# Attention: the sums of squares for the RMS norm computed as rows, copied out by ScalarE and turned by TensorE

### What is the reference?

```python
def rmsnorm(x, scale, eps=1e-08):
    norm = jnp.sqrt(jnp.sum(x * x, axis=-1, keepdims=True)) / x.shape[-1] ** 0.5
    return scale * (x / (norm + eps))
...
q = xq @ Wq.T
k = xk @ Wk.T
...
q = jnp.exp(rmsnorm(q, rms_scale))
k = jnp.exp(rmsnorm(k, rms_scale))
```

### What does the change do?

The 16 products with the squares loaded become four products with 32 columns of ones loaded and 512 squares passing. Each of the four writes its own 32 partitions of bank 6, so the sums lie there as four rows, each repeated 32 times. ScalarE copies the bank into the first half of `z`, after `keep_left`. In step 2, after that step's scores and state products, TensorE turns the four 128x128 pieces into bank 7, and VectorE reads 16 columns of it with a stride. `mean_square` waits for these transposes, and no longer for the products.

```diff
+                def keep_sums(b):
+                    act.wait_ge(S["ss"], b + 1)
+                    nc.scalar.copy(z[:, 0:HALF], PS[:, 6, :]).then_inc(S["sums"], 1)
...
                             if k_ == 1:
                                 keep_left(b + 1)
+                                keep_sums(b + 1)
...
                 keep_left(0)
+                keep_sums(0)
...
                 def squares(b):
                     pe.wait_ge(S["projc"], 4 * b + 4)
-                    for j in range(2):
-                        for t in range(TILES):
-                            n = 8 * j + t
-                            ins = mm(PS[:, 6, n:n + P], sq[j][:, P * t:P * t + P], k["ones"][:, :],
-                                     start=True, stop=True, skip_group_check=True)
+                    for g in range(4):
+                        ins = mm(PS[DH * g:DH * g + DH, 6, :], k["ones"][:, 0:DH], sq[g // 2][:, HALF * (g % 2):HALF * (g % 2) + HALF],
+                                 start=True, stop=True, skip_group_check=True)
                     ins.then_inc(S["ss"], 1)
+
+                def turn_sums(b):
+                    pe.wait_ge(S["sums"], b + 1)
+                    for t in range(4):
+                        ins = nc.tensor.transpose(PS[:, 7, P * t:P * t + P], z[:, P * t:P * t + P], k["ident"][:, :])
+                    ins.then_inc(S["sst"], 1)
...
                         if k_ in (4, 6) and not last:
                             roots(b + 1, k_ // 2 - 2, False)
+                        if k_ == 2 and not last:
+                            turn_sums(b + 1)
                         if k_:
                             values(k_ - 1)
...
                 squares(0)
+                turn_sums(0)
                 roots(0, 0, True)
...
                 def mean_square(b):
-                    dve.wait_ge(S["ss"], b + 1)
-                    TS(ssv[:, :], PS[:, 6, 0:16], 1.0 / D, None, ALU.mult).then_inc(S["ssv"], 1)
+                    dve.wait_ge(S["sst"], b + 1)
+                    TS(ssv[:, :].rearrange("p (g t) -> p g t", t=4), PS[:, 7, :].rearrange("p (t g c) -> p g t c", t=4, g=4)[:, :, :, 0], 1.0 / D, None, ALU.mult).then_inc(S["ssv"], 1)
```

More of the change, by code:

```diff
@@ L526, in attention @@
         S = {n: m.sem(n) for n in (
-            "in lam knear actK ready shift xn res turned hs diff mix proj projc xvc ss ssv root rms rb qn exp "
+            "in lam knear actK ready shift xn res turned hs diff mix proj projc xvc ss sums sst ssv root rms rb qn exp "
             "v vT g vc01 vc23 vc4 kt u Zs rzb nearp nearc vsb vTsb gsb vcsb ktsb qk kend qc qin near1 near23 um state rz rg "
```

### What did one profiled run look like?

How to read it: one execution, slowest core, us unless ns; L and a number is a source line. 1 busy time by engine, 2 the same in 40 slices (tenths; PEclk the granted TensorE clock), 3 DMA queues, 4 the chain that set the end, 5 groups by cost and what they waited for, 6 DMA issues and landing times. The chain is left out here.

```text
span 1490.1 us, 25683 instructions
## 1 busy us (share of the span) xinstructions
PE 1272.2 (85%) x9480; PEld 1003.0 (67%) x9480; DVE 1008.2 (68%) x2244; ACT 652.7 (44%) x1207; POOL 379.3 (25%) x271
## 2 busy tenths in 40 slices
PE   7459899899999969997799959999834999995998
PEld 6337677677677746773699947787634888873554
DVE  5646877787877746536799985785136498766554
ACT  4456666765675424432899703223200100113444
POOL 0031331331331200000000048888731144220111
PEclk9779999999999969998655559899976999997999
DMA  4000000000000001114100013335462000000111
GB/s 148 17 0 1 2 2 0 0 0 0 0 0 0 1 20 29 37 36 128 11 0 0 0 46 57 71 54 162 77 130 87 1 1 1 0 0 8 36 34 37
DMA packets 60297, 45.91 MB, mean 31 GB/s; under 512 B 13811, under 2 KB 54726, under 8 KB 59206
## 3 DMA queue, kind: packets, MB, share of 16 engines
q1 hardware_dynamic: 48512, 36.33, 8.0%
q0 software_dynamic: 11264, 8.66, 4.1%
q10 hardware_dynamic: 454, 0.01, 0.0%
HBM read 27.94 MB, written 17.04 MB: 30 GB/s over the span
## 5 line engine op out<-in xcount | busy, mean ns | idle before, releaser
L1577 POOL DMA_INDIRECT ex_sel<-rows,moe_lists x64 | 73.4, 1147 | 335.4 <-DVE moe_lists L1612 316.5
L1365 PE MATMUL banks<-moe_W,all_LM 128*128 (+1 forms) x512 | 117.2, 424 | 13.0 <-DVE all_LM L1462 13.0
L1365 PEld LDWEIGHTS banks<-moe_W,all_LM 128*128 128x128 f32 x512 | 112.3, 332 | 14.4 <-issue 10.4
L1504 POOL DMA_INDIRECT acc<-moe_y,moe_lists x64 | 107.4, 1678 | 24.6 <-issue 18.6
L2475 ACT COPY all_HX<-banks 128x512 f32<-128x512 f32 x32 | 17.9, 591 | 197.4 <-DVE all_stats L2557 104.6
L2447 PE MATMUL banks<-sc_YF,sc_inv 128*128 128x256 f32 x448 | 99.7, 384 | 5.1 <-ACT all_HX L2475 5.1
L2447 PEld LDWEIGHTS banks<-sc_YF,sc_inv 128*128 128x128 f32 x448 | 86.1, 193 | 18.1 <-issue 6.2
L669 ACT COPY at_pm<-banks 32x128 f32<-32x128 f32 (+1 forms) x192 | 56.6, 295 | 81.8 <-PE banks L837 79.9
L1019 DVE TENSOR_TENSOR at_pm<-banks,at_see 128x768 f32<-128x768 f32 x64 | 58.2, 952 | 42.8 <-PE banks L837 42.8
L837 PE MATMUL banks<-at_qc,at_kc 32*128 32x128 f32 x1280 | 79.7, 295 | 8.6 <-DVE at_pm L1019 2.5
L837 PEld LDWEIGHTS banks<-at_qc,at_kc 32*128 32x128 f32 x1280 | 63.9, 189 | 31.0 <-DVE at_pm L1019 14.6
(11 more groups left out here) (507 smaller groups left out, 3118.1 us busy)
## 6 DMA issues: line engine op xcount, KB each, us to landing
tok_tok<-in_x SPq DMA_DIRECT2D x4, 1024.0 KB, 8.6
acc<-all_HX SPq DMA_DIRECT2D x16, 256.0 KB, 2.3
rows<-rl_xn SPq DMA_DIRECT2D x16, 256.0 KB, 2.4
ex_W<-in_L_ffn_W SPq DMA_DIRECT2D x16, 256.0 KB
out<-ff_yo SPq DMA_DIRECT2D x16, 256.0 KB, 2.2
all_LM<-in_c_fwd SPq DMA_DIRECT2D x1, 2816.0 KB, 15.5
sc_inv<-in_c_inv SPq DMA_DIRECT2D x1, 2816.0 KB, 10.7
ex_sel<-rows,moe_lists POOLq DMA_INDIRECT x64, 2.7
```

Source lines behind the costliest of these rows:

```text
L1365: ins = nc.tensor.matmul(ps[u][:, q, :], R[u][:, P * q:P * q + P], W2[:, i * 4 + u, :, :].rearrange("p a b -> p (a b)"), start=True, stop= ...
L1504: nc.gpsimd.indirect_dma_start(acc, bass.IndirectOffsetOnAxis(ap=lists[:, e, c:c + 1], axis=0), y[e % 2][:, c, :], None, compute_op=ALU.ad ...
L1577: nc.gpsimd.indirect_dma_start(sel[e % 2][:, c, :], None, rows, bass.IndirectOffsetOnAxis(ap=lists[:, e, c:c + 1], axis=0)).then_inc(s_gat ...
```

### What were the times without the change?

| what | before |
|---|---|
| median of 3 runs (range) | 1496.25 us (1494.92 to 1499.3) |
| the profiled execution: its own time, its span | 1491.83 us, 1490.1 us |
| TensorE matmul busy in the span | 1272.2 us (85%) |
| VectorE, ScalarE, GpSimd busy | 1008.2 us, 652.7 us, 379.3 us |
| one pass of the attention loop (start of the gate, L1008, 255.27 to 309.51 us) | 54.24 us |
| TensorE busy in the stretch 292 to 346 us, about one pass | 49.58 of 54 us, granted clock 1.00 |
| the same in the stretch 80 to 130 us (the first pass) | 38.22 of 50 us, granted clock 0.81 |
| one copy 128x512 out of PSUM by ScalarE (L2475), mean | 591 ns |

### Did it help?

Run time went up by 1.7%.

The kernel got slower: 1520.79 us median (1518.49 to 1524.43, 4 runs) against 1497.22 us (1494.92 to 1499.3, 4 runs) of the kernel before, ratio 1.0172, 95% interval 1.0154 to 1.0190. The forecast was 1500.0 us with 1504.5 us as the upper end.

The account below looks back on a forecast made before the run. The prediction took the attention loop's chain of TensorE scores and VectorE or ScalarE masks as the bound. Saved product time counted nothing; transposes added 7 x 0.5 = 3.6 us to 1496.25, so 1500.0 us, range 1495.5 to 1504.5.

Parts of the forecast that it names:

- The old products fill a hole: Ahead of step 2's scores, 3.84 us of products of squares fill TensorE's wait for VectorE's second mask, not setting the next step.
- the way to a faster kernel that the prediction named: Shorter products start step 2 earlier by most of 0.8 us, transposes fill a gap: 1492.5 us; faster by over 0.3%: 0.07.
- The sizes of the parts: In each pass, eight records of 512 columns take about 1 us; ScalarE's copy, about 0.6 us, fits its idle 4.64 us.
- The transposes: After step 2's last scores, four transposes add about 0.5 us on the path, 3.6 us in seven passes.
- the saved time as mere idle time: On TensorE ahead of step 2's last scores, the 2.8 us saved on products become idle time.
- a third way: A new hole of some 2 us lowers TensorE's granted clock, costing more than the transposes; slower by over 0.3%: 0.37.
- The first pass: There the copy waits behind another ScalarE job and the turn ends about when the old products did: no gain or loss.

### Why was the prediction wrong?

The main cause of the slowdown was TensorE's granted clock. With the shorter products of squares, TensorE stood idle for 2.30 us in each pass ahead of the scores of step 2, the hole in what follows, and behind it the clock fell from 1.00 to a mean of 0.56.

- **The old products fill a hole.** The prediction said that the 16 products of squares don't set the next step, since its second half of scores waits for VectorE's mask anyway. That was right. With 12 of the 16 products left out of the kernel before, the one pass in which TensorE's clock held took 54.26 us, and 54.24 us with all of them. It also answers the way to a faster kernel that the prediction named, an earlier start of step 2: the first scores did start 1.01 us after VectorE's masks began and not 1.58 us, but the second half still waited for the second mask.
- **The sizes of the parts.** Four products side by side were put at about 1 us and took 1.04 us; ScalarE's copy was said to fit into idle time, and it did (0.59 us, and ScalarE still waited 3.78 us ahead of its next masks). Two records of 128x512 with 128 loaded columns (L794) took 1.02 us in the trace before, so four products of 32 columns took the time of one full one. The Trainium skill, in "TensorEngine Tiling (Array Packing)", section "When to Use Tiling", calls this four-fold column tiling; the trace agrees.
- **The transposes.** The prediction put four of them at 0.5 us a pass, on the path, 3.6 us in seven passes (7 x 0.52; its 1500.0 us is 1499.85 rounded). With products that nobody reads put into the hole and the rest of the change kept, a pass took 0.6 us more than before and the kernel 1498.36 us against 1495.99 us (ratio 1.0022, interval 1.0005 to 1.0038, which is 0.7 to 5.7 us and holds 7 x 0.6). The mechanism was right, and the size near.
- **The step that failed: the saved time as mere idle time.** The prediction said that the 2.8 us saved "become idle time" and gave that a price of nothing in its sum. A fall of the granted clock was named as a third way, without a time of its own, and the range left no room for it. It was the main cause of the rise from 1497.22 to 1520.79 us (ratio 1.0172, interval 1.0154 to 1.0190). After the hole of 2.30 us, TensorE's granted clock had a mean of 0.56 for the 7.78 us from the scores of step 2 to those of step 3, against 1.00 before. So the work there ran for most of that stretch at the lower of the two levels, 1.2 GHz and not 2.4 GHz: the spreading products took 3.51 us and had taken 1.93 us. It happened in each of seven passes. Filling the hole with 2.72 us of products that nobody reads brought the clock back to 1.00 and a pass from 58.02 to 54.85 us: 3.17 us a pass, 22 us in seven, are the clock, and 0.6 us a pass the transposes. With no copy, no transposes and no later mean square, only 12 of the 16 products left out of the kernel before, the clock fell in six of seven passes and the kernel took 1507.26 us against 1495.99 us. The Trainium skill says in "TensorE: Matmul & The Clock Gate", Part 1, that the throttled clock is the default and activity releases it; the traces agree, 1.00 while the products fill the wait and a mean of 0.56 after the hole.
- **Why the clock's fall was not in the sum.** The trace before had the evidence. In the first pass, after TensorE had been idle 3.78 us, eight transposes took 1.59 us and, 0.78 us of waiting later, the next eight 1.97 us, against 1.04 us inside the loop. Nearer still is the last pass of the loop, which prepares no next sequence and so has no products of squares: TensorE is idle there for 1.89 us ahead of the same scores, and behind that the clock has a mean of 0.53 (a timeline, then two stretches).

```profile
510.93 1.82 DVE L1019 TENSOR_TENSOR at_pm<-banks,at_see 128x768 f32<-128x768 f32 x2
...
511.94 2.08 PE L837 MATMUL banks<-at_qc,at_kc 32*128 32x128 f32 x16 [1.89 <-DVE at_pm L1019]
...
515.24 3.64 PE L827 MATMUL banks<-all_ident,at_rz 128*32 128x128 f32 x64
```

```profile
510.05:511.94 1.89, 0.00 (x1) 0.00 (x0) 1.82 (x4) 0.00 (x0) 0.00 (x0) 1.00 0.00 0
511.94:518.81 6.87, 6.82 (x105) 5.59 (x105) 2.36 (x9) 1.76 (x6) 0.00 (x0) 0.53 0.01 2
```

- **What that row gives.** From the end of VectorE's second mask to the scores of step 3, the last pass took 6.06 us (512.75 to 518.81), and a pass with the 16 products 3.24 us (303.18 to 306.42). An estimate from these two rows is 2.82 us a pass, 20 us in seven, and with the 3.6 us of transposes a kernel of about 1520 us. That it comes so near to the measured 1520.79 us is partly luck: the stretch of 6.87 us took 5.66 us in the last pass of the changed kernel.
- **The first pass** was said to gain and lose nothing up to the mean square. VectorE waited 7.99 us for the sums there, and 7.98 us before: right.

### What carries over to other kernels?

Before you take TensorE work out of a wait, look in the trace for a pass in which that wait already stands empty, or else for the engine's other idle gaps, read the granted clock behind them, and price the work behind the new hole at that clock. A busy row ahead of a wait may be worth nothing as work and still be worth several microseconds as activity; here 3.84 us of products cost nothing, and the 3.40 us of work behind them ran at full clock. And a shorter product that needs a copy and a turn to be of use moves work to a place where TensorE has no slack: the 0.6 us of transposes were on the path, the 2.8 us saved were not.

### What did the runs show of the hardware?

Behind an idle stretch of TensorE of 2.28 to 2.30 us the granted clock fell in each of seven passes of a loop in which it is busy for 51.1 of 58.0 us. The fall did not show at once: in the pass shown, the first eight records after the hole still took 0.71 us, as at full clock, and the next eight 1.22 us. Idle stretches of 2.02 to 2.03 us, with 12 of the 16 products left out, lowered the clock in six passes and not in one: the spreading products, 1.93 us at full clock, took 2.42 to 3.64 us in the six. In the last pass, which has no products of squares in any of the four kernels, the idle stretch is 1.89 us, and the spreading products took 2.86 to 3.64 us. So in these traces the length of a hole alone did not decide its cost, and a single pass does not tell it.
